# The eighth block's sorted rows: one indirect DMA per slot over eight slots, in place of two per slot over four

### What is the reference?

```python
h = x + L0_ffn(L0_cond(x))                 # modulated attention, 16 experts
y = L1_cond(h, ids, ...)                   # norms, tables, MLP: one row per token
routing = softmax(y @ router_w.T)          # 8 experts
top_w, top_i = top_k(routing, 2); top_w /= sum(top_w)
g, u = y @ w_gate[e].T, y @ w_up[e].T      # for the two experts e of each token
out = h + sum_e top_w[e] * (silu(g) * u) @ w_down[e].T
```

### What was edited?

`sort_due(b, n)` is called in slots n = 0 to 7 after the start of block b's sorts. Before, the fourth and the eighth block issued two sorts in each of the first four of these slots; the others one in each of eight. Now only the fourth block does so, and the eighth issues one in each of eight slots. In a slot the spread comes ahead of the sorts.

```diff
         def sort_due(b, n):
-            if b % GROUP < GROUP - 1:
+            if b != GROUP - 1:
                 sort(b, n)
             elif n < TILES:
                 sort(b, 2 * n)
                 sort(b, 2 * n + 1)
```

### Where does the old version spend its time?

One profiled execution on the slowest core, in us unless ns is written; L12 is line 12 of the kernel. 1 busy time (PEld: TensorE's weight loads), 2 busy tenths in 40 slices (PEclk: granted clock), 3 DMA queues, 4 the chain that ended last, 5 costly groups with the idle time before them and its releaser, 6 DMA issues.

```text
span 845.8 us, 12740 instructions
## 1 busy us (share of the span) xinstructions
PE 695.3 (82%) x3283; PEld 518.1 (61%) x3283; DVE 629.0 (74%) x1816; ACT 542.4 (64%) x1555; POOL 515.0 (61%) x473
## 2 busy tenths in 40 slices
PE   2113698999999999999899999897787889788990
PEld 1002475777777778777678768685455566555660
DVE  3797887889898998898889967868688966522432
ACT  5422444567686777777567768667778766666770
POOL 4944789697695795985955334444213466776651
PEclk9999999999999999999999999999979999999996
DMA  7500069397493761001003002116013222226425
GB/s 226 194 0 12 0 118 147 71 159 90 102 152 55 121 81 38 14 5 51 1 0 106 33 13 63 32 45 212 29 35 88 77 72 61 78 82 182 120 76 161
DMA packets 81767, 67.74 MB, mean 80 GB/s; under 512 B 6817, under 2 KB 74561, under 8 KB 81569
## 3 DMA queue, kind: packets, MB, share of 16 engines
q1 hardware_dynamic: 75616, 53.36, 31.1%
q0 software_dynamic: 6080, 13.58, 4.8%
HBM read 33.28 MB, written 33.63 MB: 79 GB/s over the span
## 4 chain that ended last, share of the span: by engine, by line
PE 43%; DVE 23%; ACT 11%; issue 10%; POOL 9%; DMA 2%; SPq 2%; POOLq 0%; DVEq 0%; ACTq 0%
PE bank L631 7%; PE bank L632 6%; PE bank L638 6%; POOL av_l L1938 4%; ACT terms L1747 3%; PE bank L549 3%; POOL planes L1997 3%; DVE z_l L1172 2%; PE bank L620 2%; PE bank L690 2%; PE bank L872 2%; PE bank L692 2%; PE bank L691 2%; DVE osum_l L1053 2%; DVE sc_l L1019 1%
## 5 line engine op out<-in xcount | busy, mean ns | idle before, releaser
L1944 POOL TENSOR_TENSOR zl_l<-z_l,zh_l 128x512 fp32r<-128x512 f32 x128 | 165.9, 1299 | 123.5 <-ACT zh_l L1697 122.9
L1747 ACT ACTIVATE terms<-bank,w_out_l 128x128 f32<-128x128 f32 x512 | 164.5, 501 | 74.6 <-PE bank L692 69.7
L1938 POOL TENSOR_TENSOR av_l<-sc_l,kd_l 128x512 f32<-128x512 f32 x124 | 150.2, 1242 | 32.1 <-ACT sc_l L1640 29.4
L631 PE MATMUL bank<-zh_l,wqkvhi_l 128*128 128x512 f32 x384 | 155.5, 405 | 2.3 <-ACT qT_l L1706 2.3
L632 PE MATMUL bank<-zh_l,wqkvlo_l 128*128 128x512 f32 x384 | 152.9, 398 | 0.0
L1997 POOL DMA_INDIRECT planes<-res_l,dest_l x78 | 76.7, 983 | 65.4 <-issue 32.2
L638 PE MATMUL bank<-zl_l,wqkvhi_l 128*128 128x512 f32 x384 | 113.0, 403 | 1.4 <-POOL zl_l L1944 1.4
L1172 DVE TENSOR_TENSOR z_l<-x0T_l,bank 128x512 f32<-128x512 f32 x128 | 87.1, 680 | 32.0 <-PE bank L620 29.9
L1697 ACT ACTIVATE zh_l<-z_l 128x512 fp32r<-128x512 f32 x128 | 85.4, 667 | 25.1 <-PE bank L638 20.4
L1053 DVE TENSOR_REDUCE osum_l<-av_l 128x32 f32<-128x512 f32 x128 | 82.7, 678 | 11.9 <-POOL av_l L1938 11.7
L631 PEld LDWEIGHTS bank<-zh_l,wqkvhi_l 128*128 128x128 f32 x384 | 73.6, 192 | 21.5 <-issue 5.4
(11 more groups left out here) (289 smaller groups left out, 1525.7 us busy)
## 6 DMA issues: line engine op xcount, KB each, us to landing
sorted<-zero_row SPq DMA_DIRECT2D x30, 585.0 KB, 16.3
xs_l<-sorted SPq DMA_DIRECT2D x78, 65.0 KB
pw_rows<-pw_row_l SPq DMA_DIRECT2D x32, 128.0 KB, 1.7
pw_l<-pw_rows SPq DMA_DIRECT2D x8, 512.0 KB, 3.8
parts_l<-planes SPq DMA_DIRECT2D x16, 256.0 KB, 5.4
w_ff_l<-in_w_ff SPq DMA_DIRECT2D x8, 384.0 KB, 6.6
xT_l<-in_xT SPq DMA_DIRECT2D x8, 256.0 KB, 7.6
x<-in_x_tok SPq DMA_DIRECT2D x1, 2048.0 KB, 9.3
```

Source lines behind the costliest of these rows:

```text
L631: e.matmul(bank[i], wqkv[0][:, k, i, :], zh[n % RING], start=k == 0, stop=False)
L1747: e.activation(terms[four // 2][:, :, n % 8], ob[:, col(i)], ACT.Copy, bias=0.0, scale=w_out[b % 2][:, j, n:n + 1]).then_inc(*out_act.up(b ...
L1938: e.tensor_tensor(dst, p, v, ALU.mult).then_inc(*av_made.up(av_count(b, n)[0], "av"))
L1944: e.tensor_tensor(zl[n % RING], z[n % 3], zh[n % RING].bitcast(F32), ALU.subtract).then_inc(*z_split.up(n, "z"))
```

### How long did it take before?

| what | value |
|---|---|
| time, median of 3 | 848.2 us (845.54 to 850.04) |
| profiled execution, its own time | 847.69 us |
| its span | 845.8 us |
| granted clock, mean | 0.977 |
| busy: PE / DVE / ACT / POOL | 695.3 / 629.0 / 542.4 / 515.0 us |
| sorts, L1984, POOL, two groups of 32 | 965 and 962 ns median |
| spreads, L1997, POOL, 78 | 983 ns mean |

### Faster or slower?

Run time went up by 0.58%.

| what | before | changed |
|---|---|---|
| time, median of 12 | 847.3 us | 852.0 us |
| ratio, 95% interval | | 1.0058 (1.0042 to 1.0074) |
| profiled execution, its own time | 847.69 us | 852.38 us |
| its span | 845.8 us | 850.5 us |
| granted clock, mean | 0.977 | 0.971 |

A forecast was written before the change was run, and what follows sets the result against it. GpSimd was taken as the full engine, its last sort gating the second half's tile loads and so the end. Four issues of 1.265 us delay it 5.06 us, nothing absorbing it: 848.2 + 5.1 = 853.3 us, range 850.3 to 856.5.

The forecast's parts named there:

- nothing absorbs it: At the start of the second half: TensorE already waits and later tile loads queue behind the first, so all 5.06 us reach the end.
- Four issues of 1.265 us, 5.06 us: On GpSimd: four spreads move ahead of the eighth block's last sort, issuing it 5.06 us later, at about 755.8.
- the lag of the spreads behind their results: On GpSimd: the spread at 740.60 sends a result being copied at 737.25, so moving spreads ahead costs no starving.
- from there tiles run at TensorE's own pace: After TensorE's waits in the second half: tiles run at its own pace to the end; no further gain or loss counted.
- move with the first: TensorE's second wait, for the load at 776.16, counts from the same start as the first and moves with it.
- The way to the other side, by way of the read-back: Earlier first-half spreads shorten the second wait (roughly 4 us) as much as the first grows: about 848 us; within 0.5%: 0.25.

### Why was the prediction right, and what in it was not?

The prediction was 853.3 us, slower by 5.1, from one term: the last sort moves four issues back, and nothing absorbs it. Measured were 852.0 against 847.3 us, slower by 4.9 (3.6 to 6.3).

**The cause.** The eighth block's last sort gates every load of the second half, and TensorE is already out of tiles when it lands. With seven result spreads among the sorts instead of three, first to last sort took 17.68 us, where it had been 12.66, and TensorE's first tile of the second half started at 760.76 instead of 755.89 us. Runs that changed only the slots of these eight sorts bear it out. With the pairs kept but begun four slots later the last sort went out at 756.62 us (750.72 before) and the kernel took 0.93% more (0.6 to 1.26%). With the sorts over six slots it went out at 752.97 us and the kernel took 0.52% more (0.32 to 0.71%). With all eight in one slot it went out at 746.59 us and the kernel took 0.19% less (0 to 0.38%). Single or in pairs, the sorts went out at the same pace of 1.265 us; the loss followed when the last one went out, not how they were spaced. From the last sort's issue to the end of TensorE's second wait the traces have 29.64 us in the kernel before, 30.01 and 29.34 in two traces of the changed kernel, and 29.88 in both the late pairs and the six slots: in sum the whole delay is handed on.

**Four issues of 1.265 us, 5.06 us.** Right: 17.68 less 12.66 is 5.02 us. GpSimd had a result ready for every spread that moved ahead of the last sort, as the lag of the spreads behind their results had said. The Trainium skill, "DMA: Bandwidth & Descriptors", section "Anatomy of one DMA — SWDGE (gpsimd) path", puts a fixed cost of about 2 us on each DMA issued from GpSimd; the trace agrees, with 2.27 us from the last sort's issue to its landing before and 2.44 after. That latency is paid once, behind the last sort; what grew is the time to get to it, the engine's occupation of 0.96 us and 0.30 us between two.

**Nothing absorbs it, and from there tiles run at TensorE's own pace.** The sum held, but this step did not, and that is in part luck: two effects of about 1 us each, neither in the prediction, nearly cancelled in the traces.

- The longer wait brought down TensorE's clock. Idle from 755.0 to 760.76 us, it had a granted clock of 0.50 (1.2 GHz of 2.4) from 759 to 763 us, and the first slot behind it took 3.24 us, where it had been 1.72. After the wait of 2.33 us in the kernel before, the clock was 1.00. The Trainium skill, "TensorE: Matmul & The Clock Gate", section "HAM oscillation — how this bites in real kernels", describes matmuls that start cold behind a wait for a DMA; the trace agrees. With 5.85 us of matmuls whose results nothing reads put into this wait the clock stayed at 1.00 and the slot took 1.72 us, and in the trace the end of the second wait came 1.33 us earlier (784.18 against 785.51 us). With the lower clock, late results held the last two tile loads for a free buffer of the ring, and so the read-back of the first half's partial results, which began at 774.91 us where it was 773.56 with the clock kept up.
- The second wait did not just move with the first; it shrank, from 2.77 to 1.74 us. With the clock kept up the read-back began 4.48 us and TensorE resumed 3.82 us later than in the kernel before, while the last sort was issued 4.82 us later. The 1.0 us between them lies in three stretches: the thirteen loads took 13.73 us instead of 14.07, from the first read of the read-back to the next load it was 6.69 instead of 7.08, and that load landed in 3.88 us instead of 4.16. Why each is a little shorter no run shows.

So 3.8 us of the last sort's delay plus 1.3 us of lower clock make the 5.15 us (785.51 against 780.36) that the trace has at the second wait's end. This split rests on single traces, and two traces of the changed kernel differ by 0.67 us in this stretch. The times don't resolve it either: with and without the lower clock the ratios were 1.0063 and 1.0061, each to about 2 us.

**The way to the other side, by way of the read-back.** The prediction set it aside because the sync engine reaches the read-back only after thirteen tile loads. Right for this change: the first half's last spread was issued at 768.59 us, well before the read-back at 774.91. But moving four spreads ahead of the last sort did not bring the last spread forward; it went out 4.0 us later than before (764.63), because its result stood behind TensorE's longer wait. The way by the read-back is real in the other direction: with all eight sorts in one slot the read-back began 2.4 us earlier, not the 4.1 us that the last sort had gained, because it then waited 1.2 us for the last spread, issued at 764.28 us, to land.

### What carries over to other kernels?

When one queue serves two streams, and one of them gates a whole stage, count the issues that stand ahead of the gating stream's last item and multiply by the pace of the queue: here 1.265 us each. Then ask two more things: whether the engine that waits stays idle so long that its clock falls behind the wait, and which gate comes next once the first has moved. Here an earlier last sort paid only until the spreads held the read-back: 5.0 us later cost 4.9 us, while 4.1 us earlier gave 0 to 3.2.

### What did the runs show of the hardware that was not expected?

- The granted clock of TensorE was full behind waits of 2.33, 2.77 and 1.78 us. It fell to 0.50 behind, or late in, waits of 3.33, 4.63, 4.84, 5.63, 5.76 and 8.86 us. The length of the wait alone doesn't settle it: behind a wait of 2.39 us just ahead of the eighth block's sorts the clock fell to 0.50 for about 3 us in both traces of the changed kernel, and in the kernel before it stayed full behind the same wait of 2.40 us. In the wait of 3.33 us it still gave 1.00 while TensorE stood still and was low only in the stretches after it began work again (0.70, then 0.50 until 782), at a cost of 0.8 and 0.9 us in two slots.
- The 24 matmuls of 128x512 in a row took 5.85 us, 0.24 us each from start to start, though each by itself lasts 0.40 us in the trace (median, 0.39 to 0.48), as long as the single ones of that shape in the changed kernel (L812, median 0.40): they overlap. So twelve, sized by what one lasts, filled 3.04 us and not 5.
